# Exp of the attention scores in two operations of half the columns each

## What was changed

Exp becomes two operations of 103x312, one for each half of the columns. The first waits for the first half of the subtraction alone, the second for the second half. The semaphore `e_ready` is now counted up twice a step, and the two waits of VectorE on it (before it overwrites `sd`, and before the sum) are for twice the count.

```diff
                     at_least(act, pn_ready, u)
-                    act.wait_ge(sd_ready, 2 * u + 2)
-                    nc.scalar.activation(pe_sb[:], sd[:], ACTF.Exp).then_inc(e_ready, 1)
+                    for j in range(2):
+                        act.wait_ge(sd_ready, 2 * u + j + 1)
+                        nc.scalar.activation(pe_sb[:, regions(j)], sd[:, regions(j)], ACTF.Exp).then_inc(e_ready, 1)
                     at_least(act, o_ps, u - VS + 1)
...
-                at_least(dve, e_ready, s)
+                at_least(dve, e_ready, 2 * s)
...
-                dve.wait_ge(e_ready, s + 1)
+                dve.wait_ge(e_ready, 2 * s + 2)
                 nc.vector.tensor_reduce(den[:], pe_sb[:], AX.X, ALU.add).then_inc(den_ready, 1)
```

## What the kernel has to compute

```python
def _mhsa(x, Wq, Wk, Wv, Wr):            # x: (2048, 39, 64), 2 heads of 32
    ...
    scores = jnp.einsum('bihd,bjhd->bhij', q, k)
    attn = jax.nn.softmax(scores, axis=-1)
    out = jnp.einsum('bhij,bjhd->bihd', attn, v).reshape(B, n, D)
    out = out + x @ Wr
    return jax.nn.relu(out)
...
for i in range(3):
    att = _mhsa(att, WQ[i], WK[i], WV[i], WR[i])
att_output = relu(att.reshape(B, 39 * 64) @ Wlin)
h = relu(embed_x.reshape(B, 39 * 64) @ W1 + b1)
h = relu(h @ W2 + b2)
return sigmoid(att_output + relu(h @ W3 + b3))
```

## Where the time went without the edit

| | before |
|---|---|
| time, median of 3 (lowest to highest) | 1948.36 us (1948.05 to 1951.98) |
| span of the profiled execution (its time is listed only as this span) | 1948.6 us, mean granted TensorE clock 0.997 |
| TensorE matmul busy | 1880.9 us, 97% of the span |
| VectorE busy | 1688.9 us, 87% |
| ScalarE busy | 1358.1 us, 70% |
| Exp (L624), 384 of 103x624 | 284.4 us, mean 741 ns |
| v_sb copy (L627), 768 of 103x256 | 250.3 us, mean 389 ns |
| idle of VectorE before the sum (L751), ended by Exp | 181.5 us in 281 waits |
| idle of ScalarE before Exp, ended by the subtraction | 4.8 us in 11 waits |
| idle of ScalarE before the ReLU (L608), ended by TensorE | 329.6 us in 256 waits |

### Profiler output for the unedited kernel

How to read it: one execution, slowest core, us unless ns; L and a number is a source line. 1 busy time by engine, 2 the same in 40 slices (tenths; PEclk the granted TensorE clock), 3 DMA queues, 4 the chain that set the end, 5 groups by cost and what they waited for, 6 DMA issues and landing times.

```text
span 1948.6 us, 105327 instructions
## 1 busy us (share of the span) xinstructions
PE 1880.9 (97%) x44960; PEld 1663.1 (85%) x44960; DVE 1688.9 (87%) x3771; ACT 1358.1 (70%) x3993; POOL 899.0 (46%) x949
## 2 busy tenths in 40 slices
PE   1799999999999999999999999999999999999998
PEld 0688888888888888888888888888888888888887
DVE  5688889898898989889898898989989898898987
ACT  2576777767777776777767777677777767677675
POOL 7654454545445454554545445454454545444000
PEclk9999999999999999999999999999999999999998
DMA  5111111111111111111111111111111111110000
GB/s 159 32 31 31 31 29 34 28 33 30 31 33 28 34 28 32 31 30 34 28 32 30 31 32 28 34 28 32 32 30 34 29 33 30 30 33 25 20 21 17
DMA packets 67862, 64.73 MB, mean 33 GB/s; under 512 B 24056, under 2 KB 54792, under 8 KB 67400
## 3 DMA queue, kind: packets, MB, share of 16 engines
q1 hardware_dynamic: 47432, 37.52, 6.6%
q0 software_dynamic: 19968, 20.49, 5.5%
HBM read 27.24 MB, written 0.01 MB: 14 GB/s over the span
## 4 chain that ended last, share of the span: by engine, by line
PE 92%; DVE 3%; POOL 2%; issue 2%; ACT 1%; DMA 0%; ACTq 0%; POOLq 0%
PE SV L481 21%; PE Ob L498 14%; PE X L467 14%; PE X L460 9%; PE X L462 5%; PE X L461 5%; PE Mb L435 4%; PE Mb L436 4%; PE Mb L437 4%; PE Ob L460 3%; PE Ob L462 3%; PE Ob L461 3%; POOL emb L356 2%; PE Ob L426 2%; PE Mb L453 1%
## 5 line engine op out<-in xcount | busy, mean ns | idle before, releaser
L356 POOL DMA_INDIRECT emb<-L_rec_emb_table,idx_t x624 | 662.6, 1062 | 665.1 <-PE Ob L498 479.9
L751 DVE TENSOR_REDUCE den<-sd 103x16 f32<-103x624 f32 x384 | 308.2, 803 | 186.2 <-ACT sd L624 181.5
L481 PE MATMUL SV<-yv,xs 64*39 64x142 f32 x12288 | 453.5, 285 | 2.5 <-ACT v_sb L627 1.4
L481 PEld LDWEIGHTS SV<-yv,xs 64*39 64x39 f32 x12288 | 344.2, 112 | 54.8 <-issue 28.1
L467 PE MATMUL X<-ident,pn 103*103 103x103 f32 x3072 | 343.3, 254 | 2.5 <-ACT yv L618 2.1
L608 ACT ACTIVATE xs<-Ob 128x312 f32<-128x312 f32 x256 | 110.6, 432 | 329.6 <-PE Ob L498 329.6
L498 PEld LDWEIGHTS Ob<-pt,v_sb 39*32 39x32 f32 x12288 | 265.2, 106 | 85.1 <-issue 84.0
L467 PEld LDWEIGHTS X<-ident,pn 103*103 103x103 f32 x3072 | 321.8, 171 | 18.4 <-issue 8.9
L731 DVE TENSOR_REDUCE mx<-SV 103x8 f32<-103x312 f32 x768 | 332.4, 474 | 5.3 <-PE SV L481 5.3
L736 DVE TENSOR_TENSOR sd<-SV,mx 103x312 f32<-103x312 f32 x768 | 331.2, 473 | 0.1
L333 POOL COPY xs<-embT 64x256 f32<-64x256 f32 x300 | 229.2, 764 | 213.9 <-PE Ob L498 93.9
(11 more groups left out here) (81 smaller groups left out, 2752.2 us busy)
## 6 DMA issues: line engine op xcount, KB each, us to landing
v_x<-v_sb SPq DMA_DIRECT2D x768, 39.0 KB
emb<-L_rec_emb_table,idx_t POOLq DMA_INDIRECT x624, 2.5
xs<-L_rec_W SPq DMA_DIRECT2D x19, 256.0 KB, 3.5
w<-L_rec_W SPq DMA_DIRECT2D x1, 512.0 KB
idx_in<-r_X SPq DMA_DIRECT2D x1, 312.0 KB, 4.0
b_b<-L_rec_b SPq DMA_DIRECT2D x1, 256.0 KB
b_b<-L_rec_b SPq DMA_DIRECT2D x1, 128.0 KB
w_b<-L_rec_W SPq DMA_DIRECT2D x1, 128.0 KB
```

The source lines that it names most:

```text
L356: nc.gpsimd.indirect_dma_start(out=emb[:, n % ER, f % 2 * D:(f % 2 + 1) * D], out_offset=None, in_=table, in_offset=bass.IndirectOffsetOnA ...
L481: last = nc.tensor.matmul(SV[64 * b:64 * b + F, at:at + YR], x_pair(u, e, p), yv[64 * e:64 * e + D, l, p, :], start=True, stop=True, skip_ ...
L751: nc.vector.tensor_reduce(den[:], pe_sb[:], AX.X, ALU.add).then_inc(den_ready, 1)
```

## On the chip

Change in run time: +0.29%.

| | before | after |
|---|---|---|
| time, median of 9 (lowest to highest) | 1949.18 us (1948.05 to 1951.98) | 1954.08 us (1953.56 to 1956.38) |
| span of the profiled execution | 1948.6 us | 1952.3 us (its time 1954.04 us) |
| mean granted TensorE clock | 0.997 | 0.997 |
| TensorE matmul busy | 1880.9 us | 1884.7 us |
| ScalarE busy | 1358.1 us | 1381.7 us |

The changed kernel is slower by 0.29%: ratio 1.0029, 95% interval 1.0021 to 1.0038, or 4.9 us by the medians.

What follows compares the result with a forecast made beforehand. The prediction took TensorE to bound the kernel; the added 0.06 us a step came to about zero on the path, with perhaps 1 us from start-up and tile changes. Forecast: 1948.6 us, 8 times in 10 between 1946.5 and 1951.5.

Steps and rivals of the forecast that it cites:

- TensorE bounds the kernel, so only what makes it wait can move the end: Whole kernel: TensorE holds 92% of the chain of waits, so only what makes TensorE wait can move the end.
- The early start goes unused: Middle step: subtraction over by 949.86, Exp starts at 950.59 behind two yv copies, so half the subtraction ends nothing earlier.
- The 4.8 us that ScalarE waited for the subtraction: ScalarE before Exp, whole kernel: waits for the subtraction total 4.8 us, so nowhere is much to be had.
- The second operation costs 0.06 us a step: Exp on ScalarE: two halves take some 0.68 us against 0.62, 0.06 us more, or 23 us over 384 steps.
- 0.40 us are spare between v_sb and the scores: Middle step: first v_sb copy ends at 951.60, the scores needing it start at 952.00, leaving 0.40 us spare.
- VectorE has 0.73 us in hand, so its later sum costs nothing: VectorE, middle step: sum gets Exp 0.06 us later, but the subtraction has 0.73 us in hand (949.86 to 950.59).
- The way to slower was every step paying its 0.06 us, 23 us: Every step: v_sb copies or sum bind TensorE, all 23 us show, 1971 us; slower by over 0.2% had chance 0.06.

## Looking back

### Why the prediction was wrong

1948.6 us was forecast, in a range of 1946.5 to 1951.5, with a chance of 0.91 for a change within 0.2%; measured were 1954.08 us against 1949.18, slower by 0.29% (0.21 to 0.38). The time lies outside the range and on the side that had a chance of 0.06.

**The main cause.** The second Exp operation makes VectorE late in the first few of the 24 steps of each tile (counted from 0). In step 4 VectorE has no time in hand; its lateness holds back a gather there, and the gather's data then move while TensorE starts its attended-values matmuls, which take 1.29 to 1.33 us instead of 0.79 in the tiles hit hardest: 3.2 us over 14 tiles (2.9 over all 16), of 3.5 us by which all the attended-values phases together grew and of 3.7 us by which the span grew. With two of the three gathers of step 4 issued later, the split took 1950.16 us and the whole Exp with the same move 1951.47 us: the loss was gone with the split in place, the difference being -1.3 us (-3.3 to 2.2 with 95%).

Point by point:

- *TensorE bounds the kernel, so only what makes it wait can move the end.* The first half is right, 92% of the chain before, 93% after. But the inference that only what makes TensorE wait can move the end was wrong. TensorE did not wait; its matmuls took longer, 3.8 us more busy time, and no list of waits shows that.
- *The early start goes unused.* Right in the step that was read, a middle one at 949 to 954 us, and in most others, where Exp starts behind the yv copies with the subtraction over. Wrong in steps 4 and 19, where VectorE is late and Exp now starts 0.26 and 0.30 us before the subtraction is over: with both halves behind the whole subtraction the kernel took 1959.57 us, since scores then waited for v_sb (6.8 us in 30 waits, 1.4 us in 4 before). The 4.8 us that ScalarE waited for the subtraction in the old kernel could not tell this: the split itself makes VectorE later, and the wait that the early start spares is one that the split brings.
- *The second operation costs 0.06 us a step.* It cost 0.09 to 0.10 us (Exp to v_sb 0.72 us, 0.62 before). The forecast is about two thirds of that, and its own row does not give it: twice 0.33 us is 0.66, or 0.04 more than 0.62. But it was not this term by itself that cost the time.
- *0.40 us are spare between v_sb and the scores.* That holds in the step that was read. In steps 6 to 12 the first v_sb copy ends 2.78 us into the step and the scores start at 3.02; with the 0.14 us that pass between the end of that copy and the scores where these wait for it, some 0.1 us is spare, and the second operation takes nearly all of it. In step 4 that copy ends at 2.88, and nothing is spare even before. One step stood for 24 that differ.
- *VectorE has 0.73 us in hand, so its later sum costs nothing.* This is the step that failed. It was read from a step in which VectorE idles before the sum. In step 3 the sum waits for Exp, and in the fourth tile it starts 2.58 us into the step where it was 2.36. From there to the sum of step 4 VectorE works for 5.18 us in both kernels, some of it for the dense network, and waits for no other engine. So it goes into that sum without idle time and 0.23 us later (2.92 us into the step against 2.69; 2.82 against 2.70 by the medians of 13 tiles). The second gather of step 4 ends 0.52 us after the start of that sum before and after alike (it takes 1.64 us instead of 1.43), so it is later by as much, and its data move into the attended values' first 0.2 us instead of the 0.2 us ahead. With the split in ScalarE's first five passes of a tile alone the stretch was there in 9 of 13 tiles, with the split in the others alone in none.
- *The way to slower was every step paying its 0.06 us, 23 us.* It was not that: the loss is 4.9 us, most of it in one step of 24.

It is not the sum that holds the gather, but the subtractions for the low parts, x_lo and c_lo, that VectorE runs ahead of it. In the kernel before, from 210 us on, all 137 gathers that take more than 1.0 us have one of these beside them and end 0.65 to 0.86 us after the last of them; the 353 with neither beside them take 0.94 to 0.97 us. In the fourth tile c_lo ends at 440.39 before and at 441.85 after, and the gather 0.83 and 0.81 us later. The sum follows without a pause, so that the distance to its start is the same too. This is read from the traces; no run changed x_lo or c_lo. The Trainium skill, "SBUF — State Buffer", section "SBUF: two separate sides", says that VectorE and GpSimd share a pair of ports as a lock that one of them holds for a whole instruction, and that this sets a VectorE operation with two inputs in SBUF against a GpSimd operation that reads SBUF. The trace agrees in kind: x_lo and c_lo have both inputs in SBUF, and the gather reads its indices there.

What is not settled: why TensorE's matmuls stretch when that gather is late. That its data begin to move just then is not enough by itself: with both halves behind the whole subtraction two tiles had a gather's data begin 0.01 and 0.03 us behind the start of the phase in step 4, and it took 0.79 us; there TensorE had waited some 0.3 us just before, ahead of the scores. Transfers of instructions, behind which TensorE's largest other stalls come, do not account for it: in two of the five tiles hit hardest none began in the phase or in the 3.7 us ahead of it. Nor is it settled how much the other 19 passes cost: split there alone the kernel took 1954.01 us beside 1949.97, an interval of 0.8 to 6.2 us that leaves out zero; with the gathers moved, nothing of it can be seen, up to 2.2 us. In the changed kernel's trace the attended values of steps 6, 16, 20 and 23 are longer by 2.2 us over 14 tiles, some 1.0 of it in three single stalls behind a transfer of instructions, and those of steps 14, 17 and 18 shorter by 1.5.

### What to carry to other kernels

An engine that never waits can still be slowed, so read the length of the bounding engine's phases beside its waits, and ask where each transfer will land when an engine off the path gets later. Read slack in every kind of step of a pipelined loop, above all those with extra work on the engine that will be delayed, and not in one that looks typical. Splitting an operation buys an earlier start only where its input is late, and it may itself be what makes it late.

### What the runs showed of the hardware

- The attended-values matmuls of step 4 took longer in the tiles where transfers moved at their start: 0.79 us without, 1.10 to 1.33 us with a gather's 32 KB and the transfer of v_sb close by, at a granted clock of 1.00 in the tile shown (the fourth). With two gathers issued later it was 0.88 and 0.80 us in the two tiles where v_sb's transfer began 0.15 and 0.24 us behind the start, so that transfer alone costs little. In the tile shown the stalls begin 0.3 and 0.8 us into the phase, the first as the last of the gather's packets start, the second as the last of v_sb's do; in the four others hit as hard the first begins 0.03 to 0.13 us ahead of the gather's last packet. What in TensorE or on its way to memory stalls is not settled. The Trainium skill, "SBUF — State Buffer", section "SBUF: two separate sides", says that a transfer and an engine's access have separate ports and don't slow each other; by that, the ports of SBUF are not the reason. The measurement stands all the same: with the gathers gone from the step, so was the stretch. With both halves of Exp behind the whole subtraction, two tiles had such a meeting behind a wait of TensorE of some 0.3 us, and no stretch.
- A gather is held up by some VectorE operations and not by others: 0.94 to 0.97 us with neither x_lo nor c_lo beside it, up to 1.82 us with one of them.
- TensorE's largest single stalls that no semaphore explains, 0.3 to 1.5 us, come behind transfers of the instruction queue. In 13 tiles of the kernel before there are 6, 5.1 us in all, and each ends 2.2 to 2.9 us after a 16 KB transfer of that queue began; in the changed kernel there are 11, 7.1 us, and the same holds. There are 359 such transfers in all, so most have no stall behind them, and whose instructions they carry the views do not show; that they are the cause is not shown either. Their number and size differ from one execution to the next, which makes single spans a poor measure of a difference of 5 us.
